# Order of the weight split parts in the expert steps of a gated two-layer mixture kernel

**Profiler page.** How to read it: one execution, slowest core, us unless ns; L and a number is a source line. 1 busy time by engine, 2 the same in 40 slices (tenths; PEclk the granted TensorE clock), 3 DMA queues, 4 the chain that set the end, 5 groups by cost and what they waited for, 6 DMA issues and landing times.

```text
span 813.8 us, 24778 instructions
## 1 busy us (share of the span) xinstructions
PE 734.5 (90%) x5432; PEld 462.3 (57%) x5433; DVE 559.8 (69%) x1909; ACT 418.2 (51%) x983; POOL 529.1 (65%) x459
## 2 busy tenths in 40 slices
PE   4799999972579999999999999999999999999993
PEld 4446665652345665666655666666566656656662
DVE  7567888888975767666756666666677666676641
ACT  3467777752644554445545554444455455544431
POOL 2468888882024766767676676677667766667773
PEclk9999999985789999999999999999999999999998
DMA  7822332231027999999899998999999999988885
GB/s 268 242 66 78 109 120 101 97 119 42 1 93 192 214 221 206 243 220 216 199 240 241 205 214 200 211 219 251 223 211 223 230 240 209 213 207 197 156 147 91
DMA packets 85313, 145.96 MB, mean 179 GB/s; under 512 B 8960, under 2 KB 41728, under 8 KB 85280
## 3 DMA queue, kind: packets, MB, share of 16 engines
q0 software_dynamic: 38592, 98.25, 55.5%
q1 hardware_dynamic: 46688, 47.34, 18.0%
HBM read 94.32 MB, written 51.23 MB: 179 GB/s over the span
## 4 chain that ended last, share of the span: by engine, by line
PE 58%; issue 4%; ACT 2%; DVE 1%; DVEq 1%; ACTq 1%; DMA 1%; POOL 0%; POOLq 0%
PE bank L666 31%; PE bank L772 7%; PE bank L803 4%; PE bank L808 3%; PE bank L805 3%; PE bank L807 3%; PE bank L804 3%; PE bank L793 3%; ACT wsp L568 2%; DMA out_rows<-cstage,s_i 1%; DVEq L319 1%; DVE guT L1164 0%; DVE wsp L1141 0%; ACTq L568 0%; ACTq L319 0%
## 5 line engine op out<-in xcount | busy, mean ns | idle before, releaser
L474 POOL DMA_INDIRECT out_rows<-cstage,s_i x148 | 240.6, 1626 | 123.3 <-ACT s_i L576 49.9
L666 PE MATMUL bank<-wsp,xT 128*128 x1776 | 312.9, 326 | 6.6 <-issue 5.5
L666 PEld LDWEIGHTS bank<-wsp,xT 128*128 128x128 f16 x1776 | 167.7, 98 | 103.4 <-issue 8.3
L463 POOL DMA_INDIRECT xg<-table,g_i x152 | 151.6, 997 | 98.2 <-DVE g_i L1134 43.1
L1175 DVE SCALAR_TENSOR_TENSOR th<-sil,gw,bank 128x192 f32<-128x192 f32 x148 | 61.2, 413 | 185.2 <-ACT sil L583 178.6
L583 ACT ACTIVATE sil<-bank 128x192 f32<-128x192 f32 x148 | 48.4, 327 | 154.4 <-PE bank L666 148.4
L588 ACT ACTIVATE guhl<-th 128x192 bf16<-128x192 f32 x148 | 53.6, 362 | 110.3 <-DVE th L1175 110.3
L1148 DVE COPY xT<-bank 128x1024 f16<-128x1024 f16 x150 | 102.6, 684 | 4.2 <-PE bank L772 4.2
L575 ACT ACTIVATE cstage<-bank 128x512 f32<-128x512 f32 x148 | 87.2, 589 | 28.4 <-PE bank L808 28.4
L1141 DVE TENSOR_TENSOR wsp<-wst,wsp (+1 forms) x160 | 99.0, 684 | 0.2
L772 PE MATMUL bank<-id_h,xg 128*128 128x128 f16 x1200 | 91.5, 219 | 2.2 <-DMA xg<-table,g_i 2.2
(11 more groups left out here) (220 smaller groups left out, 1025.8 us busy)
## 6 DMA issues: line engine op xcount, KB each, us to landing
wst<-in_L_ffn_w SPq DMA_DIRECT2D x32, 384.0 KB
wst<-in_L_ffn_v SPq DMA_DIRECT2D x32, 384.0 KB
wst<-in_L_ffn_w SPq DMA_DIRECT2D x32, 256.0 KB
wst<-in_L_ffn_w SPq DMA_DIRECT2D x64, 128.0 KB
cstage<-in_ctx SPq DMA_DIRECT2D x4, 1024.0 KB, 6.9
xg<-table,g_i POOLq DMA_INDIRECT x152, 5.5
out_rows<-cstage,s_i POOLq DMA_INDIRECT x148
table<-zero_row SPq DMA_DIRECT2D x4, 272.0 KB, 10.7
```

The source lines that it names most:

```text
L463: pool.indirect_dma_start(hrow_w[:, r], None, table, bass.IndirectOffsetOnAxis(ap=g_i[:, r:r + 1], axis=0))\
L474: pool.indirect_dma_start(out, bass.IndirectOffsetOnAxis(ap=s_i[:, r:r + 1], axis=0), ysb[:, r], None, compute_op=ALU.add).then_inc(s_add[ ...
L666: mm_ = pe.matmul(dst, lhs[:, (part * KD + k) * P:(part * KD + k + 1) * P], weights(w, k), start=first and k == 0 and (part, w) == (0, 0), ...
```

**Old kernel.**

- time, median of 3: 820.02 us (816.3 to 820.08)
- profiled execution, its own time: 815.58 us
- its span: 813.8 us
- TensorE matmul busy: 734.5 us (90%)
- VectorE busy: 559.8 us (69%)
- ScalarE busy: 418.2 us (51%)
- GpSimd busy: 529.1 us (65%)
- mean granted TensorE clock: 0.968
- split casts on ScalarE, L568: 160 of 618 ns
- split subtractions on VectorE, L1141: 160 of 684 ns

**Task.**

```python
# E = 32, K = 8, H = 512, F = 192; T = 2048 tokens
logits = x @ wg.T
scores = softmax(logits); weights, idx = top_k(scores, K)
weights = weights / sum(weights)
# tokens sorted by expert, group_sizes tokens for each
g = ragged_dot(xs, w1, group_sizes)
u = ragged_dot(xs, v1, group_sizes)
h = silu(g) * u
ys = ragged_dot(h, w2, group_sizes)
out = zeros((T, H)).at[t_s].add(ys * w_s[:, None])
x = x + tanh(g_ffn[0]) * out
```

**Patch.** In a step that splits weights, parts 0 and 1 now stand ahead of the tile's own work, on ScalarE and on VectorE. Part 2 stands on ScalarE behind SiLU; parts 3 and 4 stay where they were. On VectorE parts 2 to 4 stay behind the tile's work. Nothing is computed otherwise.

```diff
@@ ScalarE, m_step
                 def part(t, split):
 
+                    split(0)
+                    split(1)
                     act.wait_ge(s_mu, t.plus(1).n)
                     at_least(act, s_a, t.n)
                     act.activation(sil[:, :], pu[t.mod(2)][:, 0:F], ACT.Silu).then_inc(s_sil, 1)
-                    split(0)
+                    split(2)
 
                     act.wait_ge(s_a, t.plus(1).n)
                     at_least(act, s_hx, t.plus(-1).n)
                     act.activation(hhl[:, t.mod(2), 0:F], hid[:, t.mod(2)], ACT.Copy).then_inc(s_hh, 1)
-                    split(1)
-                    split(2)
                     if t.i is not None or t.n >= 2:
                         y_out(t.plus(-2))
                     split(3)
@@ VectorE, m_step
                     b = t.mod(2)
                     n = t.plus(1).n
 
+                    for c in range(2):
+                        split(c)
                     dve.wait_ge(s_gw, n)
                     dve.wait_ge(s_sil, n)
                     dve.wait_ge(s_mu, n)
@@
                     if t.i is not None or t.n >= 1:
                         hidT_out(t.plus(-1))
-                    for c in range(WPART):
+                    for c in range(2, WPART):
                         split(c)
```

**Forecast.** TensorE was taken to bound the kernel, so only its gaps could be won. Gains of 5, 1 and 2.5 us less a cost of 1 gave net 7.5 us, hence 812.5 us, range 806.5 to 818.5.

**Effect.** The kernel after takes 808.52 us (median of 4, 807.03 to 810.09) beside 818.85 us for the kernel before (median of 4, 816.3 to 820.08). The profiled execution took 809.66 us with a span of 807.9 us; the forecast of 812.5 us was 4 us too high, and its range (806.5 to 818.5) held the time.

What follows compares the result with a forecast made beforehand.

Steps and rivals of the forecast that it cites:

- What bounds the stage: TensorE, matmuls busy 96.75 and 98.55 of 100 us; only its gaps, 12 us in 480, can be won.
- The waits behind fourth-step splits: TensorE's waits for VectorE's late guT copy: splits end 0.7 to 0.8 us earlier, seven waits of 0.77 give 5 us.
- The issue gaps: Nine TensorE gaps of 0.61 us may partly close if its queue is no longer held so late, 2.5 us.
- The price at the head of a pass: A step at the head of a loop pass starts its casts late, costing 1 us.
- the strongest way to a slower kernel: Slow step entry: about 15 of 31 splits cost TensorE 0.8 us; 829 us. Slower by over 0.5%: chance 0.06.
- The start of the stage: First tiles of the stage, with a TensorE wait of 1.54 us, give about 1 us.

**Why the prediction was right in its total, and wrong in where the time came from.**

The main cause of the 8.8 us: a split of the weights had made VectorE's copy of the transposed hidden values late, and TensorE lost time behind it, 15.5 us over the 30 splits that follow the first. With two of five parts at the head of the step TensorE loses 6.6 us there, and another 1.2 us less at the stage's first tiles. The largest part are nine splits in the second step of a loop pass (a pass has four steps, each of one tile), 7.0 us: with the new order there alone the kernel took 809.82 beside 817.51 us (ratio 0.9915). That the total came so close is in part luck, as two terms were far off in opposite directions.

- **What bounds the stage.** The prediction said that only TensorE's gaps can be won. Right: its busy time stayed at 734 us, and the tiles that had no gap kept their 3.645 us.

- **The waits behind fourth-step splits.** Forecast: about 5 us, seven waits of 0.77 us closed by 0.7 each, because VectorE's splits end earlier with a shorter tail. Measured: 5.4 us, eight splits, 7.49 to 2.04 us. The size was right and the reason was wrong. With VectorE left as before, five subtractions in one stretch, and only ScalarE's casts moved, this loss fell nearly as far, to 2.43 us. What counts at the loop's turn, from the fourth step to the next pass, is when ScalarE's last cast ends. It ends 0.66 us earlier after SiLU's start (3.97 to 3.31 us), as only one cast instead of three now stands between SiLU and the copy of the output, which starts 1.60 instead of 2.25 us behind SiLU. VectorE's next product starts 2.15 to 2.28 us behind that cast in all of before, after, the run with only ScalarE's casts moved and one with an extra copy ahead of the last two casts, while the time from VectorE's own last subtraction varied from 0.18 to 1.17 us. The traces show the path: VectorE's sequencer, which reads the program and branches, waits for that cast before it takes the loop's branch, and the product starts 2.02 to 2.09 us after this wait ends. The Trainium skill, page "Advanced Engine Details and Errata", section "Sequencer and Instruction Queues", says that the sequencer executes control instructions itself and that engine instructions can be queued meanwhile. The trace agrees: in the kernel before, the branch stands at 336.07 us, while the subtractions ran until 336.86.

- **The issue gaps.** Forecast: nine gaps of 0.61 us, named "issue" by the profile, "may partly close" if TensorE's queue is held less long, 2.5 us. Measured: all nine closed, and they were worth 0.78 us a tile, 7.0 us. The condition was the right one, and this is the term that was most mis-sized. These gaps stood at the first product of a pass, after a split in the second step of the pass before. The copy had ended 0.39 us ahead of the down product that reads it; after the change it is 1.19 us ahead. When only the copy was moved forward, by another order of VectorE's work in the third step, with the split parts untouched, it was 1.55 us ahead, and the loss went from 7.0 to 1.5 us. With only ScalarE's casts moved the loss stayed, 7.1 us, so it is VectorE's shorter stretch of subtractions that counts here. The label "issue" hid a wait for VectorE: TensorE's sequencer waits for the copy, begins to close the pass (the loop's counter and branch) 0.66 us after it, and starts the next pass's first weight load 1.73 us later, 2.4 us behind the copy in all, while the matmuls already queued last 1.8 us. Moving only the copy excludes the weight loads and the loop itself as sole causes. One more case points the same way: in the kernel after, late rows held TensorE for 0.36 us in a fourth step, no copy was late, and the next pass again began with a gap of 0.61 us. The Trainium skill, page "Runtime: NRT & Kernel Launch", section "Instruction fetch mechanics", says that a taken branch forces a fetch when its target lies outside the two pages that the engine holds. That is not what the gaps are: in the trace before, the last transfer of instructions starts at 299.0 us, in the loop's first pass, and the nine gaps stand between 393.9 and 679.7 us.

- **The price at the head of a pass.** Forecast: 1 us. Measured: 4.0 us, seven new gaps of 0.48 to 0.73 us. ScalarE gets into the first step of a pass only 1.19 to 1.46 us after its last work, so two casts there delay SiLU by about 1 us, and VectorE's product by 1.8 us, as it stands behind the second subtraction. With the old order kept in that one step the gaps were gone and the kernel took 804.75 beside 817.55 us (ratio 0.9843 instead of 0.9893). The prediction had named this mechanism, also as the strongest way to a slower kernel (15 new gaps of 0.8 us), but gave no working for the 1 us in its sum. The copy had ended 1.5 us ahead of its reader in such a step; the delay of 1.8 us used that up, and the down product started 0.40 us behind the copy's end.

- **The start of the stage.** Forecast 1 us, measured 1.2 us (7.78 to 6.57 us from the first SiLU to the first down product's last matmul). ScalarE's casts alone do not give it: with only these moved it stayed 7.78. VectorE's parts alone were not tried.

- **The sum.** Forecast 7.5 us: 5 + 1 + 2.5 - 1. In the traces 5.4 + 1.2 + 7.0 + 0.5 (third step, not forecast) - 4.0 - 0.9 = 9.2 us, where the 0.9 is two tiles behind a row gather that came late in this one execution; 8.8 us is what the runs measured. Two terms were wrong by 4.5 and 3.0 us in opposite directions and in part cancelled.

**What to carry to other kernels.**

Where a loop body holds several tiles, sort the time lost by the place in the body where the extra work stands: here the same two parts at the head gained 0.78 us in the second step and lost about 0.58 us in the first. Idle time that a step showed in the middle of the body was not there at the loop's turn. Look also for the last wait ahead of the loop's branch: here the sequencer had to be through it before the next pass could begin. A gap marked "issue" at a loop's turn can be a late operand of the product before it; look how far ahead of its reader that operand was ready.

**What the runs showed of the hardware.**

- The turn of this loop, whose body branches on loaded values, was not free and was mostly hidden. VectorE took 2.02 to 2.09 us from the end of its last wait to its next product, behind every fourth-step split of seven profiled executions. TensorE took 1.72 to 1.74 us from the loop's counter and branch to the next pass's first weight load behind second-step splits. ScalarE took 1.19 to 1.46 us from its last work to the next pass's first cast, while within the pass its casts followed its last work directly.
- The turn showed as a gap only where the queued work was shorter than it. VectorE's subtractions (to 336.86 us) ran on while its sequencer took the branch (336.07 us), and a ScalarE that had two casts queued at the turn went on to SiLU without a gap (335.41 us, behind casts that ended at 335.51 us by the profile).
- A hold need not show as idle time. In the fourth-step splits (all eight before, seven of eight after) TensorE's down product started 0.40 to 0.41 us behind the end of the copy that it reads, before and after alike; before, the trace names a wait of 0.75 to 0.81 us; after, it shows 0.11 to 0.17 us of idle time, and the tile still takes 3.92 us or more instead of 3.645.
